# Routing, placing and sending tokens in one stretch, and a 12-row bf16 product for counts and biases in the GRU

### What is the reference?

```python
# layer 1, GNN: agg is the sum over a node's edges of relu(...) @ W2.T + b2
gx = agg @ W_ih.T + b_ih
gh = h @ W_hh.T + b_hh
r = sigmoid(xr + hr); z = sigmoid(xz + hz); n = tanh(xn + r * hn)
x = x + (1.0 - z) * n + z * h
# layer 2, experts, on xt = layernorm(x)
logits = xt @ Wr + br
top_p, top_idx = top_k(softmax(logits), 2)
weights = top_p / top_p.sum(axis=-1, keepdims=True)
xn = (xt - mu) * rsqrt(var + LN_EPS)          # a second layer norm
h = gelu((xn * ln_g + ln_b) @ W1 + b1); y = h @ W2 + b2     # per expert
out = (weights[:, :, None] * sel).sum(axis=1)
```

### What does the change do?

The counts and the bias rows are each cut into three bf16 parts, and the products of the nine pairs (twelve rows with the ones) are made by one bf16 pass in place of the f32 pass. The token rows are zeroed from ScalarE's queue ahead of its work in the GRU, no longer from the sync queue behind the gates. The product of the candidates has two PSUM buffers instead of three. The router multiplies the unnormalised rows and corrects the logits by mean and scale afterwards; its second layer norm is computed from the statistics of the first. Routing, placing and sending are one stretch, in which all normalised rows are kept, and the expert biases are loaded with the weights. Groups 0 to 4 of the records go beside the GRU, 5 and 6 beside the router, 7 to 25 beside the experts.

```diff
-EARLY, MIDDLE = 6, 8
+EARLY, MIDDLE = 5, 7
...
-def gru_phase(nc, m, gates, shared=None):
+def gru_phase(nc, m, gates, tokens, shared=None):
...
-        cT = [a.sb(f"g_cT{b}", [2, T]) for b in range(2)]
+        cT = [a.sb(f"g_cT{b}", [12, T], BF16) for b in range(2)]
+        count = a.sb("g_count", [T, NT, 12], BF16)
...
-        p_n = [a.ps(f"g_pn{b}", [T, 512]) for b in range(3)]
+        p_n = [a.ps(f"g_pn{b}", [T, 512]) for b in range(2)]
+        p_c = a.ps("g_pc", [12, 1024], BF16)
...
+            pe.wait_ge(counted, 8)
...
             def turn(t):
-                after(pe, copied, t - 1)
+                after(pe, copied, t)
...
-                nc.tensor.transpose(p_s[t % 2][0:2, 256:256 + T], m.acc[:, t, D:D + 2],
-                                    m.ident[0:T, 0:T]).then_inc(turned, 1)
+                nc.tensor.transpose(p_c[:, 0:T], count[:, t, :],
+                                    m.ident_b[0:T, 0:T]).then_inc(turned, 1)
...
-                after(pe, pre_n, t - 2)
+                after(pe, pre_n, t - 1)
...
-                    last = nc.tensor.matmul(out, cT[b][:, :], m.fold_rows[:, h], start=False, stop=True)
+                    last = nc.tensor.matmul(out, cT[b][:, :], m.fold_parts[:, h], start=False, stop=True)
...
+            act.wait_ge(cleared, 1)
+            for i in range(MB // some):
+                act.dma_start(tokens.rearrange("(p r) c -> p r c", p=B)[:, i * some:(i + 1) * some, :],
+                              blank[:, :, :]).then_inc(filled, 16)
             in_order(NT, [(2, open_gates), (0, copy), (2, squash)])
+            act.wait_ge(filled, 16 * (MB // some))
...
+            step = steps(dve, counted, 0)
+            step(nc.vector.memset(count[:, :, :], 1.0))
+            step(nc.vector.tensor_copy(count[:, :, 0], m.acc[:, :, D]))
+            step(nc.vector.tensor_tensor(left[:, :], m.acc[:, :, D], count[:, :, 0], ALU.subtract))
...
+def split_rows(nc, m, shared=None):
...
+            step(nc.vector.tensor_copy(part[0][:, :], m.fold_rows[:, :]))
+            step(nc.vector.tensor_tensor(m.fold_rows[:, :], m.fold_rows[:, :], part[0][:, :], ALU.subtract))
...
+            for i in range(4):
+                for j in range(3):
+                    act.dma_start(m.fold_parts[3 * i + j:3 * i + j + 1, :], part[j][i // 3:i // 3 + 1, :]).then_inc(spread, 16)
...
+def route_tokens(nc, m, wr, br, shared=None):
...
+            def turn(t):
+                after(pe, copied, t - 1)
+                for j in range(2):
+                    last = nc.tensor.transpose(p_t[t % 2][:, j * T:(j + 1) * T], m.x[:, t, j * B:(j + 1) * B],
+                                               m.ident[0:T, 0:T])
+                last.then_inc(turned, 1)
...
+                pe.wait_ge(copied, t + 1)
+                for j in range(2):
+                    last = nc.tensor.matmul(p_l[:, t * NEX:(t + 1) * NEX], xT[t % 2][:, j, :], w[:, j, :],
+                                            start=(j == 0), stop=(j == 1))
+                last.then_inc(mul, 1)
...
+            for t in range(NT):
+                last = nc.vector.bn_aggr(mv[:, t, :], m.stats[:, t, :])
...
+            for t in range(NT):
+                last = nc.vector.tensor_scalar(m.xn[:, t, :], m.x[:, t, :], mv[:, t, 0:1], scale[:, t:t + 1],
+                                               ALU.subtract, ALU.mult)
+            last.then_inc(m.normed, 1)
+
+            dve.wait_ge(mul, NT)
+            link(nc.vector.tensor_tensor(logit[:, :, :], p_l[:, 0:NT * NEX].rearrange("p (t e) -> p t e", t=NT),
+                                         first[:, :].unsqueeze(2).to_broadcast([T, NT, NEX]), ALU.mult))
+            link(nc.vector.tensor_tensor(logit[:, :, :], logit[:, :, :], offset[:, :, :], ALU.add))
...
+def place_tokens(nc, m, bucket_dram, shared=None):
...
+            dve.wait_ge(m.routed, 1)
...
+            nc.vector.tensor_copy(m.slot[:, :], posf[:, :]).then_inc(m.slotted, 1)
...
 def send_tokens(nc, m, tokens, shared=None):
...
+            pool.wait_ge(m.normed, 1)
+            pool.wait_ge(m.slotted, 1)
+            for c in range(2 * NT):
+                nc.gpsimd.indirect_dma_start(
+                    out=tokens, out_offset=bass.IndirectOffsetOnAxis(ap=m.slot[:, c:c + 1].bitcast(U32), axis=0),
+                    in_=m.xn[:, c % NT, :], in_offset=None).then_inc(sent, 16)
...
                 with phase(nc) as side:
-                    normed = normalize(nc, m, "l1_", m.ln, side)
-                    router_phase(nc, m, io["L0_ffn_Wr"], io["L0_ffn_br"], normed, side)
-                    load_experts(nc, m, io["L0_ffn_W1"], io["L0_ffn_W2"], side)
+                    route_tokens(nc, m, io["L0_ffn_Wr"], io["L0_ffn_br"], side)
+                    load_experts(nc, m, io["L0_ffn_W1"], io["L0_ffn_W2"], io["ln_b_cols"], io["b1_cols"], side)
                     scatter_records(nc, m, "se_", io["recs2"], m.dst_pos, m.dst_local, m.src_i, None, side, EARLY,
                                     MIDDLE)
-                dispatch(nc, m, "dm_", m.expert[:, :], T, 2 * NT, NEX, 1, MB, m.slot[:, :], None,
-                         io["expert_dram"], m.block_expert[:, :], B)
-                with phase(nc) as side:
+                    place_tokens(nc, m, io["expert_dram"], side)
                     send_tokens(nc, m, io["tokens"], side)
-                    shift_biases(nc, m, io["ln_b_cols"], io["b1_cols"], side)
+                    shift_biases(nc, m, side)
```

More of the change, by code:

```diff
@@ L176, in _ @@
             link(nc.vector.memset(m.ones[:, :], 1.0))
[L179 to L281, removed]
@@ L665, in row_to_all @@
     return v.rearrange("(a d) -> a d", a=1).to_broadcast([rows, v.shape[0]])
-def gru_phase(nc, m, gates, shared=None):
+def gru_phase(nc, m, gates, tokens, shared=None):
     H = 2 * D
+    some = 8
     with phase(nc, shared) as a:
+        blank = a.sb("t_blank", [B, some, D])
+        cleared, filled = a.sem("t_cleared"), a.sem("t_filled")
         sT = [a.sb(f"g_sT{b}", [B, 2, T]) for b in range(2)]
-        cT = [a.sb(f"g_cT{b}", [2, T]) for b in range(2)]
+        cT = [a.sb(f"g_cT{b}", [12, T], BF16) for b in range(2)]
+        count = a.sb("g_count", [T, NT, 12], BF16)
+        left = a.sb("g_left", [T, NT])
         gate = [a.sb(f"g_gate{b}", [T, 3 * D]) for b in range(4)]
@@ L728, in squash, with _ @@
                 nc.scalar.activation(cand[t % 2][:, :], cand[t % 2][:, :], ACT.Tanh).then_inc(squashed, 1)
+            act.wait_ge(cleared, 1)
+            for i in range(MB // some):
+                act.dma_start(tokens.rearrange("(p r) c -> p r c", p=B)[:, i * some:(i + 1) * some, :],
+                              blank[:, :, :]).then_inc(filled, 16)
             in_order(NT, [(2, open_gates), (0, copy), (2, squash)])
+            act.wait_ge(filled, 16 * (MB // some))
+        @block.gpsimd
+        def _(pool):
+            nc.gpsimd.memset(blank[:, :, :], 0.0).then_inc(cleared, 1)
         @block.vector
         def _(dve):
+            step = steps(dve, counted, 0)
+            step(nc.vector.memset(count[:, :, :], 1.0))
+            step(nc.vector.tensor_copy(count[:, :, 0], m.acc[:, :, D]))
+            step(nc.vector.tensor_tensor(left[:, :], m.acc[:, :, D], count[:, :, 0], ALU.subtract))
+            step(nc.vector.tensor_copy(count[:, :, 3], left[:, :]))
+            step(nc.vector.tensor_tensor(count[:, :, 6], left[:, :], count[:, :, 3], ALU.subtract))
+            for i in range(3):
+                nc.vector.tensor_copy(count[:, :, 3 * i + 1], count[:, :, 3 * i])
+                nc.vector.tensor_copy(count[:, :, 3 * i + 2], count[:, :, 3 * i]).then_inc(counted, 1)
             def pre(t):
@@ new lines, in send_tokens, with _ @@
+        sent = m.indirect_sems(1)[0]
+        block = a.block()
+        @block.gpsimd
+        def _(pool):
+            pool.wait_ge(m.normed, 1)
[4 more added lines that the diff above has]
+                    in_=m.xn[:, c % NT, :], in_offset=None).then_inc(sent, 16)
+            pool.wait_ge(sent, 16 * 2 * NT)
@@ L878, in _, with shift_biases @@
+def shift_biases(nc, m, shared=None):
+    with phase(nc, shared) as a:
+        p_b = a.ps("b_pb", [B, 512])
+        shifted = a.sem("b_shifted")
+        block = a.block()
         @block.tensor
         def _(pe):
-            pe.wait_ge(w_in, 32)
-            def turn(k, b):
-                t = 2 * k + b
-                pe.wait_ge(staged, t + 1)
-                after(pe, copied, t - 1)
-                for j in range(2):
-                    last = nc.tensor.transpose(p_t[b][:, j * T:(j + 1) * T], ln[b][:, j * B:(j + 1) * B],
-                                               m.ident[0:T, 0:T])
-                last.then_inc(turned, 1)
@@ L891, in multiply @@
-            def multiply(k, b):
-                t = 2 * k + b
-                pe.wait_ge(copied, t + 1)
-                after(pe, found, t - 1)
-                for j in range(2):
```

(156 more changed lines are left out.)

205 lines of the change are left out of this document (110 added, 95 removed).

### What did one profiled run look like?

The page is one execution under the profiler, slowest core; times in us unless marked ns, Lnnn a source line. Parts: engine busy times, 40 slices in busy tenths (PEclk is TensorE's granted clock), DMA queues, the critical chain, the costliest instruction groups (busy, mean ns, idle before and its releaser), DMA issues. The chain is left out here.

```text
span 2860.1 us, 53359 instructions
## 1 busy us (share of the span) xinstructions
PE 2146.7 (75%) x10465; PEld 1587.0 (55%) x10466; DVE 1687.2 (59%) x5601; ACT 1060.4 (37%) x3564; POOL 1870.3 (65%) x1990
## 2 busy tenths in 40 slices
PE   1007698559999999999475999996567666666787
PEld 0002233248888888844474999994355555555455
DVE  8817870047777777757421222224488888887556
ACT  0002011036666666622201333334444545444532
POOL 3767777767766666567457777775577777776320
PEclk9559555579999999999557999997698988888899
DMA  7343344435544444524622111113444444447000
GB/s 258 69 99 95 80 92 95 84 89 130 126 119 117 118 119 116 90 71 153 251 63 63 38 36 36 37 37 90 98 106 106 106 106 104 105 107 124 4 15 31
DMA packets 404079, 270.47 MB, mean 95 GB/s; under 512 B 313359, under 2 KB 352337, under 8 KB 402930
## 3 DMA queue, kind: packets, MB, share of 16 engines
q0 software_dynamic: 82816, 146.48, 20.3%
q1 hardware_dynamic: 310046, 106.05, 15.6%
q10 hardware_dynamic: 11092, 16.66, 2.0%
HBM read 198.17 MB, written 70.14 MB: 94 GB/s over the span
## 5 line engine op out<-in xcount | busy, mean ns | idle before, releaser
L1149 POOL DMA_INDIRECT sb_a_got<-scratch_table,sb_a_rec x464 | 449.4, 968 | 160.5 <-issue 120.0
L561 POOL DMA_INDIRECT sb_m_got<-scratch_b_table,sb_m_tail x440 | 416.5, 947 | 194.6 <-issue 115.0
L1702 POOL DMA_INDIRECT scratch_recs<-sb_rec,sb_ss_pos x384 | 369.1, 961 | 132.2 <-issue 120.3
L1268 PE MATMUL ps_a_po<-sb_a_got,sb_a_probT 128*125 128x258 f32 x928 | 291.8, 442 | 178.4 <-issue 116.4
L380 POOL DMA_INDIRECT scratch_recs<-sb_sd_rec,sb_sd_pos x288 | 287.6, 998 | 100.8 <-issue 86.1
L1268 PEld LDWEIGHTS ps_a_po<-sb_a_got,sb_a_probT 128*125 128x125 f32 x928 | 177.9, 213 | 230.8 <-issue 159.5
L649 PE MATMUL ps_m_seg<-sb_m_msg,sb_m_oh 128*125 128x257 f32 x880 | 285.8, 407 | 11.2 <-issue 10.9
L639 PE MATMUL ps_m_pre<-sb_w1c,sb_m_attrT 128*128 128x256 f32 x880 | 263.5, 381 | 0.4 <-ACT sb_m_ohT L613 0.4
L587 DVE TENSOR_TENSOR sb_m_msg<-ps_m_pre,sb_m_got 128x256 f32<-128x256 f32 x440 | 186.6, 424 | 98.6 <-PE ps_m_pre L641 93.9
L595 DVE TENSOR_TENSOR sb_acc<-sb_acc,ps_m_seg 125x257 f32 x440 | 186.3, 423 | 57.8 <-issue 33.2
L1080 ACT ACTIVATE sb_e_hid<-ps_e_ph,sb_b1s 128x128 f32<-128x128 f32 x448 | 121.6, 382 | 265.5 <-PE ps_e_ph L1051 260.7
(11 more groups left out here) (347 smaller groups left out, 4499.8 us busy)
## 6 DMA issues: line engine op xcount, KB each, us to landing
scratch_recs<-sb_fs_blank SPq DMA_DIRECT2D x22, 660.0 KB, 10.1
sb_m_attr<-scratch_recs SPq DMA_DIRECT2D x220, 64.0 KB
sb_rec<-in_edge_attr SPq DMA_DIRECT2D x26, 512.0 KB
scratch_gates<-sb_hg_row ACTq DMA_DIRECT2D x25, 375.0 KB
sb_g_gate<-scratch_gates SPq DMA_DIRECT2D x25, 375.0 KB
sb_w1s<-in_L_ffn_W SPq DMA_DIRECT2D x8, 1024.0 KB
sb_w2s<-in_L_ffn_W SPq DMA_DIRECT2D x8, 1024.0 KB
sb_a_got<-scratch_table,sb_a_rec POOLq DMA_INDIRECT x464
```

What stands on the lines that cost most here:

```text
L561: nc.gpsimd.indirect_dma_start(out=got[b][:, :], out_offset=None, in_=b_table, in_offset=bass.IndirectOffsetOnAxis(ap=tail[b // 2][:, b % ...
L1149: nc.gpsimd.indirect_dma_start(out=got[b][:, h, :], out_offset=None, in_=table, in_offset=bass.IndirectOffsetOnAxis(ap=rec[b][:, h, 1:2].b ...
L1268: last = nc.tensor.matmul(p_o[b % 2][:, 0:HC], probT[b % 4][:, h * T:(h + 1) * T], got[b][:, h, :], start=(h == 0), stop=(h == 1))
L1702: nc.gpsimd.indirect_dma_start(out=recs, out_offset=bass.IndirectOffsetOnAxis(ap=at.bitcast(U32), axis=0), in_=rec[b][:, g, :], in_offset= ...
```

### What were the times without the change?

| what | before |
|---|---|
| time, median of 3 runs | 2861.39 us (2860.16 to 2861.85) |
| the profiled execution's own time | 2861.97 us |
| its span | 2860.1 us |
| busy: TensorE / VectorE / ScalarE / GpSimd | 2146.7 / 1687.2 / 1060.4 / 1870.3 us |
| mean granted TensorE clock | 0.846 |

### What happened to the run time?

| what | before | after |
|---|---|---|
| time, median of 4 runs | 2861.62 us (2860.16 to 2862.94) | 2817.03 us (2812.55 to 2819.1) |
| the profiled execution's own time | 2861.97 us | 2819.1 us |
| its span | 2860.1 us | 2817.2 us |
| busy: TensorE / VectorE / ScalarE / GpSimd | 2146.7 / 1687.2 / 1060.4 / 1870.3 us | 2138.3 / 1667.8 / 1052.9 / 1868.6 us |
| mean granted TensorE clock | 0.846 | 0.844 |

What follows compares the result with a forecast made beforehand. Three successive stretches were touched, each ending for another reason, the GRU bound by TensorE. GRU 29 us plus routing 32 us minus 1 us beside the experts gave 60 us: 2801 us, 2787 to 2817 us in 8 of 10 cases.

Steps and rivals of the forecast that it cites:

- The f32 product in the GRU falls to a quarter: GRU tiles: bf16 products of counts and biases fall to a quarter, gaining 1.0 of 1.27 us wait, 25 us over 25 tiles.
- Cutting the counts and seven fills on ScalarE cost 4 us: GRU, ahead of the first tile: cutting counts on VectorE and issuing seven fills on ScalarE costs some 4 us.
- The late fill holds the border: Border from GRU to router: the token-row fill, issued last, likely holds it; issued first it gives back some 8 us.
- GpSimd with five groups just keeps up: GRU stretch: GpSimd, with five groups of records instead of six, just keeps up; no time of its own charged.
- The router reaches the slots after 44 us and sending begins after 45: Router to first token: slots known after about 44 us, sending begins after 45 us instead of 77.5, gaining 32 us.
- The sending is unchanged: Sending of the tokens, after the first token: claimed to stay unchanged, forecast 0 us.
- The nineteenth group beside the experts costs 1 us: Expert stretch: one moved group, some 22 us of GpSimd, just fits its 26.6 us idle time; 1 us charged.
- The rival: GRU: TensorE's lower clock costs 72 us against 40 us from router and fill, near 2893 us; no separate chance given.

### Why the prediction named the right gains and oversized them

The forecast was 2801 us, a gain of 60; measured were 2817.03 us, a gain of 45 us (ratio 0.9842 [0.9825, 0.9859]). **The main cause of the gain is two things: the rebuilt routing, placing and sending, which cut the time from the router's start to the first token from 77.5 to 48.7 us, and the bf16 product for counts and biases, which cut a GRU tile from 4.92 to 4.09 us.** Each was undone alone. With the old routing put back the kernel took 2844.58 us (ratio 0.9945), and the time to the first token was 78.6 us again. With the f32 product put back it took 2839.76 us (ratio 0.9931), the tile was 4.92 us again, and the GRU stretch 20.9 us longer. Inside the routing the traces give 20.0 of the 28.8 us to TensorE's products, which start 2.6 us into the stretch, beside the normalising, instead of 23.4 us into it, behind it; the other 8.8 us come from the borders, the copies and the placing.

- **The f32 product in the GRU falls to a quarter, and 1.0 us a tile is gained: 25 us.** The mechanism was right, since TensorE was what VectorE waited for; the size was off. By the distances between starts the product fell from 1.68 to 0.60 us, 36%, and its neighbours took 0.25 us back: the turning of the counts, now bf16 between f32 work, went from 0.37 to 0.52 us, and the f32 product behind it from 1.82 to 1.91 us. So 0.83 us a tile and 20.9 us in all came, not 25, and TensorE still paces a tile: VectorE waits 0.45 us for it. A quarter was assumed, and no row then showed it. The cost before was also read too high: 50 products of 658 and 50 of 436 ns make 2.2 us a tile, their busy time 1.9, and the distances between starts 1.68.
- **Cutting the counts and seven fills on ScalarE cost 4 us.** This term was mis-sized: with the fill moved back behind all gate loads, the head and the tiles were 9.4 us shorter, 3.8 us of it by a clock that rose sooner. Issuing seven 1 MB fills keeps ScalarE for 7.31 us, and its first copy, on which every product waits, starts at 1232.98 us instead of 1227.00. The first gates came 17.4 us into the stretch instead of 13.0, at clock 0.50, and one tile then waited 1.97 us for its gates, whose loads share the DMA engines with the fill (392 GB/s); with the fill behind the loads no tile waited for them.
- **The late fill holds the border, and issued first it gives back 8 us.** The 8 us came, the gain did not. With the fill put back behind all gate loads and everything else kept, the border was 8.8 us again, but the first gates came 6.4 us sooner and the tiles took 3.0 us less: the GRU stretch took 123.8 us against 124.7, and the kernel 2811.28 us, ratio 0.9835 [0.9814, 0.9857]. So the 8.5 us of border were paid for in the same stretch, by the term above. The fill was also not alone at that border: with the fill early and the sixth group of records back beside the GRU, the next stretch began 9.6 us after GpSimd's last scatter and the GRU took 142.5 us. Which of the two held the border in the kernel before is not shown: there GpSimd's last scatter ended 14.2 us ahead of it, and the DMA engines moved nothing from 1364 us on, 7 us ahead of it. A trailing wait that is removed is worth only what the next holder, and the new place of its work, leave of it.
- **GpSimd with five groups just keeps up.** It does, with its last scatter over at 1334.5 us and VectorE's last work at 1348.2 us; taking the sixth group away was necessary, as the 142.5 us with it show.
- **The router reaches the slots after 44 us and sending begins after 45.** Slots came after 46.0 us, the first token after 48.7. TensorE paces the router: it runs at clock 0.50, spends 1.15 us a tile, and VectorE waits 13.12 us for its products, although these now begin at once. The last 2.2 us are GpSimd's second group: with one group moved away from there, the token left after 46.5 us. 28.8 of the 32 us came.
- **The sending is unchanged.** It became 2.2 us longer. In every run with the 50 sends written out straight, GpSimd pauses 3.5 to 3.7 us ahead of the 40th token; with the old loop in stretches of its own it doesn't. What the pause is was not tried.
- **The nineteenth group beside the experts costs 1 us.** It cost 2 to 4. GpSimd had 26.6 us idle there before and a group takes some 22 us, but some 9 us of that idle time belong to the tail after its last scatter, so only some 17 us were free. VectorE's wait at that border went from 2.33 to 4.42 us. The other 1.7 us lie ahead of the first block's answer, which came 28.1 us into the stretch instead of 26.3; the granted clock of the first 20 us was 0.59 instead of 0.67. A further group made the stretch 22.6 us longer: nothing is left there.
- **The rival: TensorE, no longer full, gets its lower clock in the GRU, 2893 us.** It did not come, as the clock was 1.00 from 1250 to 1340 us, with TensorE busy for 89.25 of these 90 us. The mechanism exists, though: with the sixth group of records back beside the GRU a wait of 5.33 us for one gate load was followed by a clock of 0.56 and by tiles of 7.0 and 6.4 us.

The miss of 17.1 us between the 60 and the 42.9 us of the profiled spans adds up: 5.7 us in the GRU (4.1 of it the product), 3.2 in the router, 2.2 in the sending, 2.8 beside the experts, and 3.2 us in stretches whose code is the same, which is within their spread.

### What carries over to other kernels?

Where a stretch ends in a chain that crosses engines, look first for what keeps the slowest engine of the chain from starting, then count the borders and staging copies up to the first transfer that the next stretch needs: here TensorE's products beside the normalising gave 20.0 us, and the borders, the copies and the placing 8.8. Size a cheaper product by the distance between starts in the trace, and take off what its neighbours lose when the type changes between them. An idle engine's gap is not all room: take off the tail that it has after its last transfer, and price a moved transfer also at the engine that now issues it and at the loads that it now runs beside.

### What did the runs show of the hardware that was not expected?

- Seven DMAs of 1 MB cost the engine that issues them 7.3 to 7.7 us on ScalarE's queue and 7.1 to 8.5 us on the sync queue, 1.0 to 1.2 us each; on ScalarE that time stands ahead of its first copy. The fill ran at some 390 GB/s from either. The Trainium skill (DMA: Bandwidth & Descriptors, Rules for kernel authors) says that spreading DMAs over issuing engines brings no bandwidth and only saves issue time; the traces agree, and here the issue time was moved to an engine that had less of it to give.
- GpSimd's stretch does not end with its last scatter: where it is the last engine at work, 9.0 to 11.3 us follow (9.6 with six groups beside the GRU, 9.0 to 11.3 with 19 groups beside the experts, 10.4 with 20) in which it does nothing that the profile shows. What they consist of was not tried.
- From 1350 to 1380 us TensorE was busy for 28.91 of 30 us and was granted 0.50 throughout, while VectorE waited for the router's products. At the start of the GRU the clock rose at different times: with the same fill on ScalarE's queue it was 1.00 from 1236 us on with the sixth group of records back beside the GRU, where the gate products had begun at 1230.1 us, and only from some 1246 us in the kernel after, where they had begun at 1234.4. What makes the difference was not tried.
